# Three edge-weighted sum layers of a graph network: 42 of 98 source tiles go through a stored fp32 matrix

## The edit

Three of every seven chunks of two source tiles (42 of the 98 tiles) are called direct. In the first sum layer (k = 2) TensorE copies a direct tile's weights to all 128 feature columns for both halves of the block, that is, to 128 partitions of PSUM (eight matmuls); VectorE multiplies them with the fp8 0/1 matrix into a 128x1792 fp32 tile in SBUF (two instructions); this tile is stored to memory, and four fp32 matmuls multiply it with the fp32 features of the source tile and sum into two PSUM banks over all direct tiles of the block. In layers k = 3 and 4 a direct tile's fp32 matrix is read back from memory, through three buffers, and only the four fp32 matmuls are done: no bf16 parts, no weight copy, no multiply and no add for it. Its fp8 chunk isn't read then. The other 56 tiles go as before, with one PSUM buffer for the weights where there were two. Since the features in `node` are now operands to the end of a layer, each block's result goes to memory, and is read back to `node` when the layer is done. Some semaphores are merged with others, which changes no order.

```diff
...
+PERIOD = 7
+DIRECT_AT = (1, 3, 5)
+DIRECT_CHUNKS = [c for c in range(CHUNKS) if c % PERIOD in DIRECT_AT]
+NORMAL_CHUNKS = [c for c in range(CHUNKS) if c % PERIOD not in DIRECT_AT]
+D_TILES = CHUNK_TILES * len(DIRECT_CHUNKS)
+N_TILES = CHUNK_TILES * len(NORMAL_CHUNKS)
+A_RING = 3
+A_TILE = 2 * BLOCK
...
+        weighed_d = [dram(f"weighed_d{u}", [BLOCKS * len(DIRECT_CHUNKS) * P, A_TILE]) for u in range(CHUNK_TILES)]
+        acc_d = dram("acc_d", [P, NODE_COLS])
...
+        A_AT = RING * CHUNK // 4
+        weighed_t = [ring_f[:, A_AT + i * A_TILE:A_AT + (i + 1) * A_TILE] for i in range(A_RING)]
+        block_sum = ring_f[:, A_AT + A_RING * A_TILE:A_AT + A_RING * A_TILE + BLOCK]
...
+                if k == MAX_PASSES + 1:
+                    for s in range(A_RING):
+                        sp.wait_ge(made_kept[s], 16 * BLOCKS * (D_TILES // A_RING) + 16)
+                before = k * BLOCKS * NT + BUMP
+                def tiles_behind(turn, hi, last):
+                    return turn * NT + (before + hi + 1 - (NT if hi > last else 0))
                 with sp.Fori(0, BLOCKS) as turn:
                     tiles_at = sp.snap(turn * (NT * BLOCK))
                     tiles = codes[:, bass.ds(tiles_at, NT * BLOCK)].rearrange("r (h n) -> r h n", h=NT)
                     for c in range(CHUNKS):
                         if k >= MAX_PASSES and c % (W_TILES) in (0, 3):
                             wc = 2 * (c // W_TILES) + (c % W_TILES == 3)
-                            sp.wait_ge(tile_ps, turn * NT + (k * BLOCKS * NT + W_TILES * (wc - 1) + BUMP))
+                            sp.wait_ge(tile_ps, turn * NT + (before + W_TILES * (wc - 1)))
                             for kind in range(1, KINDS):
                                 sp.dma_start(
                                     w_ring[(kind - 1) * W_TILES:kind * W_TILES, wc % 2, :].rearrange("p (h n) -> p h n", h=2),
                                     tiles[kind:2 * KINDS:KINDS, wc * W_TILES:(wc + 1) * W_TILES, :]
                                     .rearrange("r h n -> h r n")).then_inc(w_in[wc % 2], 16)
+                        if k > MAX_PASSES and is_direct(c):
+                            made_at = sp.snap(turn * (len(DIRECT_CHUNKS) * P) + DIRECT_CHUNKS.index(c) * P)
+                            for u in range(CHUNK_TILES):
+                                d = number(CHUNK_TILES * c + u)
+                                c_before, u_before = divmod((d - A_RING) % D_TILES, CHUNK_TILES)
+                                hi_before = CHUNK_TILES * DIRECT_CHUNKS[c_before] + u_before
+                                sp.wait_ge(tile_ps, tiles_behind(turn, hi_before, CHUNK_TILES * c + u))
+                                sp.dma_start(weighed_t[d % A_RING], weighed_d[u][bass.ds(made_at, P), :]).then_inc(made_in[d % A_RING], 16)
+                            continue
                         rows_at = sp.snap(turn * (CHUNKS * P) + c * P)
-                        sp.wait_ge(tile_ps, turn * NT + (k * BLOCKS * NT + CHUNK_TILES * (c - RING + 1) + BUMP))
-                        sp.dma_start(ring_8[:, c % RING, :], dense[bass.ds(rows_at, P), :]).then_inc(chunk_in[c % RING], 16)
+                        if k <= MAX_PASSES:
+                            s = c % RING
+                            if k == MAX_PASSES and is_direct(c):
+                                sp.wait_ge(tile_done, turn * NT + (taken_before(k) + CHUNK_TILES * (c - RING + 1)))
+                            else:
+                                sp.wait_ge(tile_ps, turn * NT + (before + CHUNK_TILES * (c - RING + 1)))
+                        else:
+                            n = NORMAL_CHUNKS.index(c)
+                            s = n % RING
+                            c_before = NORMAL_CHUNKS[(n - RING) % len(NORMAL_CHUNKS)]
+                            sp.wait_ge(tile_ps, tiles_behind(turn, CHUNK_TILES * c_before + 1, CHUNK_TILES * c))
+                        sp.dma_start(ring_8[:, s, :], dense[bass.ds(rows_at, P), :]).then_inc(chunk_in[s], 16)
+                if k >= MAX_PASSES:
+                    sp.wait_ge(acc_kept, 16 * BLOCKS * (k - MAX_PASSES + 1))
+                    sp.wait_ge(block_done, BLOCKS * (k + 1) + BUMP)
+                    sp.wait_ge(table_in, 16 * NG * (k + 1))
+                    sp.dma_start(node[:, :], acc_d).then_inc(acc_back, 16)
...
                 def copy_weights(turn, hi):
+                    m = number(hi)
                     sc.wait_ge(tile_ps, turn * NT + (k * BLOCKS * NT + hi + 1 + BUMP))
-                    if hi == 0:
+                    if m == 0:
                         sc.wait_ge(block_done, turn + (k * BLOCKS + BUMP))
-                    if hi >= 5:
-                        sc.wait_ge(tile_added, turn * (NT - 2) + ((k - MAX_PASSES) * BLOCKS * (NT - 2) + hi - 4 + BUMP))
-                    to, at = acc[hi] if hi < 2 else prod[hi % 3], 4 * (hi % 2) + 2
-                    sc.copy(to.rearrange("p (h n) -> p h n", h=2), psum[:, at:at + 2, 0:HALF_BLOCK]).then_inc(w_copied, 1)
+                    if m >= 5:
+                        sc.wait_ge(tile_added, turn * (N_TILES - 2) + ((k - MAX_PASSES) * BLOCKS * (N_TILES - 2) + m - 4 + BUMP))
+                    to = acc[m] if m < 2 else prod[m % 3]
+                    sc.copy(to.rearrange("p (h n) -> p h n", h=2), psum[:, 4:6, 0:HALF_BLOCK]).then_inc(w_copied, 1)
+                def keep_made(turn, hi):
+                    d = number(hi)
+                    c, u = divmod(hi, CHUNK_TILES)
+                    sc.wait_ge(tile_done, turn * NT + (taken_before(k) + hi + 1))
+                    sc.dma_start(weighed_d[u][bass.ds(turn * (len(DIRECT_CHUNKS) * P) + DIRECT_CHUNKS.index(c) * P, P), :],
+                                 weighed_t[d % A_RING]).then_inc(made_kept[d % A_RING], 16)
...
-                            for hi in (2 * c, 2 * c + 1):
-                                copy_weights(turn, hi)
+                            if not is_direct(c):
+                                for hi in (2 * c, 2 * c + 1):
+                                    copy_weights(turn, hi)
+                            if k == MAX_PASSES and c and is_direct(c - 1):
+                                for hi in (2 * c - 2, 2 * c - 1):
+                                    keep_made(turn, hi)
                         if c >= late:
                             keep_steps(turn, last, c - late)
                     for c in range(CHUNKS - late, CHUNKS):
                         keep_steps(turn, last, c)
+                    if k >= MAX_PASSES:
+                        sc.wait_ge(block_done, turn + (k * BLOCKS + 1 + BUMP))
+                        sc.dma_start(acc_d[:, bass.ds(turn * BLOCK, BLOCK)], block_sum).then_inc(acc_kept, 16)
...
             def close_block(k, turn):
-                op = ALU.add if k >= MAX_PASSES else ALU.max
-                v.wait_ge(tile_done, turn * NT + (k * BLOCKS * NT + NT + BUMP))
-                if k >= MAX_PASSES:
-                    v.wait_ge(tile_added, turn * (NT - 2) + ((k - MAX_PASSES) * BLOCKS * (NT - 2) + NT - 2 + BUMP))
-                v.wait_ge(table_in, 16 * NG * (k + 1))
-                v.tensor_tensor(node[:, bass.ds(turn * BLOCK, BLOCK)], acc[0], acc[1], op).then_inc(block_done, 1)
+                v.wait_ge(tile_done, turn * taken_per_block(k) + (taken_before(k) + taken_per_block(k)))
+                if k < MAX_PASSES:
+                    v.wait_ge(table_in, 16 * NG * (k + 1))
+                    v.tensor_tensor(node[:, bass.ds(turn * BLOCK, BLOCK)], acc[0], acc[1], ALU.max).then_inc(block_done, 1)
+                    return
+                n = N_TILES - 2
+                v.wait_ge(tile_added, turn * n + ((k - MAX_PASSES) * BLOCKS * n + n + BUMP))
+                v.wait_ge(acc_kept, turn * 16 + (k - MAX_PASSES) * BLOCKS * 16)
+                v.tensor_tensor(block_sum, acc[0], acc[1], ALU.add).then_inc(block_added, 1)
+                v.wait_ge(block_added, turn + ((k - MAX_PASSES) * BLOCKS + 1))
+                if k == MAX_PASSES:
+                    v.wait_ge(direct_ps, turn * D_TILES + (D_TILES + BUMP))
+                else:
+                    v.wait_ge(tile_ps, turn * NT + (k * BLOCKS * NT + NT + BUMP))
+                v.tensor_tensor(halves(block_sum), halves(block_sum), psum[:, 6:8, 0:HALF_BLOCK], ALU.add).then_inc(block_done, 1)
...
             def sum_block(k, turn):
-                done = (k * BLOCKS * NT + BUMP)
-                added = ((k - MAX_PASSES) * BLOCKS * (NT - 2) + BUMP)
+                done = taken_before(k)
+                added = ((k - MAX_PASSES) * BLOCKS * (N_TILES - 2) + BUMP)
+                per_block = taken_per_block(k)
+                def taken(hi):
+                    return hi + 1 if k == MAX_PASSES else number(hi) + 1
                 def add_tile(hi):
-                    v.wait_ge(tile_done, turn * NT + (done + hi + 1))
-                    if hi >= 4:
-                        v.wait_ge(tile_added, turn * (NT - 2) + (added + hi - 3))
```

(192 more changed lines are left out.)

50 lines of the change are left out of this document (16 added, 34 removed).

## What the kernel has to compute

```python
def _sage_pool_layer(x, src, dst, W_pool, b_pool, W_self, W_neigh, bias):
    m = jax.nn.relu(x[src] @ W_pool + b_pool)
    agg = jax.ops.segment_max(m, dst, num_segments=N_NODES)
    return x @ W_self + agg @ W_neigh + bias
# two of these, tanh between; then layernorm, relu, and:
for i in range(3):                                   # the sum layers
    agg = jax.ops.segment_sum(x[src] * edge_atten, dst, num_segments=n)
    h = (agg + x) @ W1[i] + b1[i]
    h = relu(batchnorm(h, gamma[i], beta[i]))
    x = relu(h @ W2[i] + b2[i])
```

## Baseline

| | before |
|---|---|
| time, median of 3 runs | 9924.82 us (9917.32 to 9950.34) |
| profiled execution: time, span | 9996.05 us, 9994.2 us |
| busy TensorE matmul / VectorE / ScalarE / GpSimd | 60% / 84% / 34% / 66% of the span |
| chain that ended last, by engine | VectorE 34%, TensorE 21%, issue 18%, DMA 13%, GpSimd 10% |
| DMA, mean over the span | 150 GB/s |
| granted TensorE clock, mean | 0.863 of full |

### Profiler output for the unedited kernel

One profiled execution on the slowest core, in us unless ns is written; L12 is line 12 of the kernel. 1 busy time (PEld: TensorE's weight loads), 2 busy tenths in 40 slices (PEclk: granted clock), 3 DMA queues, 4 the chain that ended last, 5 costly groups with the idle time before them and its releaser, 6 DMA issues.

```text
span 9994.2 us, 186417 instructions
## 1 busy us (share of the span) xinstructions
PE 6040.4 (60%) x57703; PEld 3664.1 (37%) x57703; DVE 8380.1 (84%) x16367; ACT 3431.5 (34%) x3765; POOL 6617.9 (66%) x5174
## 2 busy tenths in 40 slices
PE   1000551055566568888677777777777777777777
PEld 0000331033333334555444444444444444444444
DVE  7499992077777767878899999989999999999998
ACT  0000442066666640000233333333333334333333
POOL 2731777744444427777488788668888867888884
PEclk8555665588888889989899999999999999999999
DMA  4200222099999978888455555435555544555554
GB/s 138 59 22 1 20 20 57 20 309 309 314 315 316 311 235 182 217 197 195 145 132 136 134 134 134 132 110 136 135 134 135 133 112 126 136 132 136 132 135 116
DMA packets 756532, 1496.35 MB, mean 150 GB/s; under 512 B 305229, under 2 KB 318984, under 8 KB 754588
## 3 DMA queue, kind: packets, MB, share of 16 engines
q1 hardware_dynamic: 492441, 1030.82, 31.1%
q0 software_dynamic: 169648, 174.14, 17.1%
q10 hardware_dynamic: 93268, 277.07, 7.0%
HBM read 1159.71 MB, written 321.78 MB: 148 GB/s over the span
## 4 chain that ended last, share of the span: by engine, by line
DVE 34%; PE 21%; issue 18%; DMA 13%; POOL 10%; ACT 2%; DVEq 1%; SPq 0%; ACTq 0%; POOLq 0%
PE psum L1701 15%; DVE scr L1348 11%; DMA ring<-codes 9%; DVE scr L1339 9%; POOL weight_list L645 8%; DVE state L1267 5%; PE psum L1712 4%; DMA ring<-dense 3%; DVE ring L1292 2%; ACT ring L865 1%; DVE node L1148 1%; POOL rows L650 1%; POOL ring L637 1%; DMA ring<-in_dst,agg_t 1%; DVE node L1183 1%
## 5 line engine op out<-in xcount | busy, mean ns | idle before, releaser
L1701 PE MATMUL psum<-ring,parts 128*64 128x448 fp8e4 x41160 | 4688.8, 370 | 2639.4 <-DVE scr L1348 1264.1
L650 POOL DMA_INDIRECT rows<-table,idx_list x3640 | 4863.0, 1336 | 2027.7 <-issue 1070.7
L1701 PEld LDWEIGHTS psum<-ring,parts 128*64 128x64 bf16 x41160 | 2624.1, 113 | 4688.8 <-issue 3983.8
L880 ACT COPY scr<-psum 128x896 f32<-128x896 f32 x2058 | 1863.5, 906 | 2932.7 <-PE psum L1712 2838.0
L1348 DVE TENSOR_TENSOR scr<-psum,scr 128x896 f32<-128x896 f32 x2058 | 2216.7, 1077 | 158.8 <-ACT scr L880 145.0
L1339 DVE TENSOR_TENSOR scr<-scr 128x896 f32<-128x896 f32 x2016 | 2168.1, 1075 | 0.0
L1324 DVE TENSOR_TENSOR scr<-psum,scr 128x896 f32<-128x896 f32 x1344 | 1453.5, 1081 | 514.2 <-DMA ring<-codes 374.3
L865 ACT CAST ring<-ring 128x1792 fp8e4<-128x1792 bf16 x686 | 1122.1, 1683 | 927.6 <-DVE ring L1292 925.9
L1267 DVE SCALAR_TENSOR_TENSOR state<-state,same_st,rows 128x64 f32<-128x64 f32 x3640 | 1005.0, 276 | 439.4 <-DMA rows<-table,idx_list 405.9
L1712 PE MATMUL psum<-w_ring,w_pick 128*64 128x448 bf16 x8232 | 1197.2, 358 | 0.0
L645 POOL DMA_INDIRECT weight_list<-ell_w_d,scr x728 | 771.4, 1060 | 461.9 <-issue 244.5
(11 more groups left out here) (204 smaller groups left out, 2826.5 us busy)
## 6 DMA issues: line engine op xcount, KB each, us to landing
ring<-dense SPq DMA_DIRECT2D x1372, 448.0 KB
ring<-codes SPq DMA_DIRECT2D x686, 448.0 KB
dense<-ring ACTq DMA_DIRECT2D x343, 448.0 KB, 6.8
list_sums<-state ACTq DMA_DIRECT2D x280, 416.0 KB
rows<-table,idx_list POOLq DMA_INDIRECT x3640
w_ring<-codes SPq DMA_DIRECT2D x882, 24.5 KB
table<-node SPq DMA_DIRECT2D x60, 256.0 KB, 3.0
weight_list<-ell_w_d,scr POOLq DMA_INDIRECT x728
```

The costliest lines, as they stand in the source:

```text
L650: pool.indirect_dma_start(out=rows[:, s, i, :], out_offset=None, in_=table, in_offset=bass.IndirectOffsetOnAxis(ap=at, axis=0)).then_inc(g ...
L880: sc.copy(to.rearrange("p (h n) -> p h n", h=2), psum[:, at:at + 2, 0:HALF_BLOCK]).then_inc(w_copied, 1)
L1701: last = pe.matmul(bank[at + half][h * D:(h + 1) * D, 0:HALF_BLOCK], part[:, tile], of, start=n == 0, stop=n == 2)
```

## Expected

VectorE was taken to bound the sum layers before; after, TensorE, with DMA nearly as tight in layers k = 3 and 4. Sum: 9925 - 160 + 100 + 30 = 9895 us, range 9480 to 10,600 us.

## Timing with the edit

New time over old: 1.0183, so slower.

The changed kernel takes 10111.82 us (10096.44 to 10119.37, 4 runs) against 9922.58 us, a ratio of 1.0183 with a 95% interval of 1.016 to 1.0206: 1.8% slower. Forecast were 9895 us and faster as the likelier side.

A forecast was written before the change was run, and what follows sets the result against it.

The forecast's parts named there:

- The later layers: Layers k = 3 and 4: TensorE takes over, 32 us for 14 tiles, 1570 us a layer, -80 us each, -160 together.
- The step that failed: Layer k = 2: TensorE 36 us for 14 tiles against VectorE's 34, so about 36 us and +100 us.
- in which VectorE runs dry: Layer k = 2: the fp32 matmuls come in pairs that leave VectorE without work; part of the +100 us.
- The stores: Layer k = 2: writing the made matrices to memory, 270 MB, was said to fit, with no time added.
- The readback: Reading the result back, exposed at the end of each sum layer: about 10 us each, +30 us in all.
- The fp32 products of a tile: Direct tiles: four fp32 products, 3.8 us one after the other, about 2.3 us if the column halves overlap partly.
- the queue: Layers k = 3 and 4: +202 MB at 329 GB/s adds 615 us, DMA 1455 us a layer, nearly as tight.
- The strongest way to the other side: Sum layers: fp32 products don't overlap, 38 us later and 45 first, about 10,900 us; slower in all had chance 0.42.

## Review

### Why the prediction was wrong

**What the time is made of.** The main cause of the slower kernel is the making of the fp32 matrices in the first sum layer: it cost about 380 us by the ratios and 349 by the traces. With that layer left all plain and the two later layers as in the change, the kernel took 0.98 of the time before (0.9736 to 0.9865), against 1.0183 with the making. The later layers repay 230 us by the traces. In the first sum layer no engine is busy all the time (of the 289 us of a block VectorE is busy for 230, TensorE for 214). The cost is waiting, in several places at once, between VectorE and TensorE and for the stores.

**The step that failed** was the first sum layer, priced at 36 us for 14 tiles where VectorE alone needs 34: +100 us in the layer. It compared TensorE's work with VectorE's, took the larger, and put the stores and the hand-overs between the two at nothing. 14 tiles took 41.3 us (a block, 98 tiles, 289.1 us), and the layer lost 342. VectorE's work is nearly what it was, 230 us a block for 224: its products for a made tile take 1085 ns each. But it stood idle 59 us a block instead of 10. A made tile is one whose fp32 matrix is made here; they come in pairs, with two or four plain tiles between. By place, in the trace of the change:

- about 19 us a block where TensorE comes from a pair of fp32 products (3.2 us in a row). So the forecast's "in which VectorE runs dry" was right, and this alone is 133 us in the layer, more than the 100 forecast for it.
- 13.5 us before the first plain tile behind a made pair, which is the late release below.
- 13.4 us before the second tile of a made pair, 7.8 of them for a buffer that is still being stored and 4.3 for its weights.

These waits stand in for each other. With nearly all fp32 products of the layer left out a block took 286.1 us instead of 289.1: the first wait went, the other two grew from 27 to 44 us, and the clock fell. With the products spread over the next two tiles a block took 296.1 us. No run takes the full change apart completely.

**The late release.** A made tile needs its weights on all 128 partitions for both halves of the block. There is no bank for the second set, so it goes to the bank of the picked features. VectorE frees a plain tile's bank after the first of its two operations, and had freed a made tile's only after the second. TensorE (12 and 4 matmuls, 1.9 us) and ScalarE's copy (0.91 us) must be done between that and VectorE's need for the next but one tile. One made tile of VectorE work (2.09 us and a fold of 0.28) doesn't cover them. About 0.44 us is missing at full clock, an estimate from these numbers, and the trace of the change has 0.37 us in the 73 of 126 cases with full clock, and 1.0 us in the others; a release after the first product gives 1.1 us more. In a kernel without the products and the stores and with a second weight buffer a block took 272.5 us; with the release moved from the second product to the first it took 241.7 us. That is 31 of the 39 us by which that kernel was above the old block. It isn't the wait alone: 0.37 us for each of the 21 made pairs of a block make 8 us, and the granted clock rose from 0.803 to 0.895 in the same step. The rest came together with the clock, and the two were not taken apart. In the full change the early release is hardly worth 31 us a block, since VectorE waits only 13.5 us in that place. There the early release with two weight buffers has no room, as the products take two of the eight banks, and neither it nor the changed order with one weight buffer was run.

**The stores** that were to "fit" cost 13 us a block (289.1 to 276.2), 14 in the kernels without products: about 90 us in the layer. The DMA engines had room for them (share 0.78), but a store holds one of three buffers: VectorE waited 57 us in total for a buffer to be stored. That more comes from what those waits set off is argued, not shown.

**The clock** went down when TensorE had less to do or longer gaps. The granted clock was 0.976 of full in the old blocks, 0.908 in the change and 0.785 with the products left out. In the kernel without products and stores TensorE had been idle for 2 to 3 us before 111 of its groups of 12 matmuls; the median group took 2.45 us, at a mean clock of 0.62. With the early release the idle time was 1 to 2 us in 133 cases, the median group took 1.33 us, at a mean clock of 0.85. The Trainium skill, "TensorE: Matmul & The Clock Gate", in the section on a second failure mode with cycling through PSUM queues, says that short idle gaps between groups of matmuls can make the clock swing between its two levels and cost throughput. The traces agree: in the change 317 of 1734 us of six blocks were at 1.2 GHz, before 67 of 1402. How much of a block the clock alone costs was not isolated, and it stands as a rival to the late release in the kernels without products.

**The later layers** were forecast at 80 us less each, with 10 to read the result back. Together they gained 230. DMA is the likely bound, with a share of 0.92 and 315 us in which TensorE stood idle for a made tile to land. Two terms were too large. The fp32 products of a tile took 1.72 us, not 2.3. The forecast had 3.8 us for four one after the other, from one of 512 columns before the change, so the two column halves overlap. The page "FP8 and Floating Point Precision" of the Trainium skill gives four passes for true fp32 (TensorE Precision Notes), and four products of 448 columns, four passes, at 2.4 GHz make 2.99 us one after the other, an estimate, also more than was measured. And the queue moved 363 GB/s where the rows of before gave 329, with rows of 7,168 instead of 3,584 bytes in most of its bytes. The readback was about 14 us at the end of each sum layer (VectorE idle 13.71 us on the first), near the forecast of 10.

**The strongest way to the other side**, products that don't overlap and 10,900 us, did not happen. The kernel got slower for reasons that were not on the list, since the sum counted busy time for each engine and never followed one bank, or one buffer, from release to reuse.

### What to carry to other kernels

Where two engines hand a few PSUM banks to and fro, draw one bank's cycle: release, the other engines' work in a row, next need. A new kind of tile that holds the bank for one operation longer can cost more than the operation, though no engine has more to do. Before adding a buffer, see which wait is last: in a kernel without the fp32 products a second weight buffer gave nothing (286.1 and 286.5 us a block), and, the stores left out too, a different order of two products gave 31 us a block, with a higher clock as part of it. Leaving one thing out tells little when several waits stand side by side: here the others grew into the gap. Count VectorE's waits by place in each trace as well. And a step that is to be repaid by later ones needs its price measured by itself, by leaving it out.

### What the runs showed of the hardware

- With less work on TensorE its clock was lower and the time nearly the same: with the products left out it was busy for 1178 of 1880 us at a granted clock of 0.78, against 0.91 with them, and a block took 286 us instead of 289.
- With one wait of TensorE shortened, and the same work, the clock rose from 0.803 to 0.895 and its busy time in a block fell from 176 to 151 us.
- Four fp32 matmuls of 128x448 that write two halves of the partitions took 1.72 us at full clock. After 7.59 us of idle the same eight records took 3.25 us, at a granted clock of 0.50:

```profile
7701.58 1.72 PE L1904 MATMUL psum<-ring,node 128*64 128x448 f32 x8 [0.88 <-DMA ring<-weighed_d]
...
7710.90 3.25 PE L1904 MATMUL psum<-ring,node 128*64 128x448 f32 x8 [7.59 <-DMA ring<-weighed_d]
```

- A VectorE product of a PSUM fp32 and an SBUF fp8 operand with fp32 output, 128x896, took 1085 ns, as long as one with an fp32 operand from SBUF (1087 ns).
